# A graph layer's sum over edges: fp32 products replaced by three exact bf16 parts

### Which function is being tuned?

```python
gauss = jnp.exp(-0.5 * jnp.sum(diff * diff / (EPS + sigma[None] ** 2), axis=-1))
xj = x[src] @ g
msg = jnp.sum(xj.reshape(e, k, cout) * gauss[:, :, None], axis=1)   # k = 3, cout = 32
summed = jax.ops.segment_sum(msg, dst, num_segments=n)
```

### What does the change do?

`of4` moves to one PSUM tile (it was two SBUF buffers), and `mixed` to a PSUM bank that the end of the stage uses. Each value of `of4` is cut into three bf16 parts: ScalarE copies `of4` to bf16, VectorE subtracts that from `of4` in place, ScalarE copies the rest to bf16, and VectorE subtracts once more. `row1` becomes bf16. TensorE does three bf16 products for one fp32 product. Four of the 13 one-hots go to ScalarE, as relu(1 - |row - iota|), in two passes each. VectorE's products and the first sum are cut in other pieces. The order of VectorE's work in a step is now the mixing, the order for the next gathers, four one-hots, a subtraction, five one-hots, a subtraction.

```diff
-        mixed = sb("mixed", [P, HB, F])
-        of4 = [sb(f"of4{b}", [P, HB, 4, F]) for b in two]
-        row1 = [sb(f"row1{b}", [P, HB, TALL]) for b in two]
+        of4 = ps("of4", [P, HB, 4, F])
+        part = [[sb(f"part{b}{k}", [P, HB, 4, F], BF16) for k in range(3)] for b in two]
+        row1 = [sb(f"row1{b}", [P, HB, TALL], BF16) for b in two]
+        apart = sb("apart", [P, TALL])
+        by_dve = HB - 4
...
+        mixed = ps_turn[0][:].rearrange("p q c -> p (q c)")[:, 0:HB * F].rearrange("p (t f) -> p t f", f=F)
...
+                pieces = ((0, 4), (4, 8), (8, HB))
...
-                    for at, end in ((0, 5), (5, 9), (9, HB)):
+                    for at in range(0, HB, 3):
+                        end = min(at + 3, HB)
...
+                def one(step, b, turn, first=False, last_pair=False):
+                    if not first:
+                        dve.wait_ge(summed, step - 1)
+                        dve.wait_ge(parted, step)
+                    mix(step, b, turn)
+                    if not last_pair:
+                        index_of(step + 2, b)
+                    one_hots(step, b, range(by_dve // 2))
+                    dve.wait_ge(cut, step * 2 + 1)
+                    for at, end in pieces:
+                        here = nc.vector.tensor_sub(of4[:, at:end], of4[:, at:end], part[b][0][:, at:end])
+                    here.then_inc(rest, 1)
+                    one_hots(step, b, range(by_dve // 2, by_dve))
+                    ch.wait()
+                    dve.wait_ge(cut, step * 2 + 2)
+                    for at, end in pieces:
+                        here = nc.vector.tensor_sub(part[b][2][:, at:end], of4[:, at:end], part[b][1][:, at:end])
+                    here.then_inc(parted, 1)
...
-                        pe.wait_ge(ready, i * 2 + (b + 1))
+                        pe.wait_ge(parted, i * 2 + (b + 1))
+                        pe.wait_ge(hots, i * 8 + (4 * b + 4))
                         for j in range(HB):
-                            for k in two:
-                                last = nc.tensor.matmul(ps_sum[k][:], of4[b][:, j, :, :].rearrange("p k f -> p (k f)"),
-                                                        row1[b][:, j, k * COLS:(k + 1) * COLS], start=False, stop=False)
+                            for of in part[b]:
+                                for k in two:
+                                    last = nc.tensor.matmul(ps_sum[k][:], of[:, j, :, :].rearrange("p k f -> p (k f)"),
+                                                            row1[b][:, j, k * COLS:(k + 1) * COLS], start=False, stop=False)
...
+                def one_hots(step, b, js):
+                    for j in js:
+                        act.wait_ge(hots, step * 4 + (j - by_dve))
+                        nc.scalar.activation(apart[:], iota[:], ACT.Abs, bias=g.edge_row[:, bass.ds(step * HB + j, 1)], scale=-1.0).then_inc(aparts, 1)
+                        act.wait_ge(aparts, step * 4 + (j - by_dve + 1))
+                        nc.scalar.activation(row1[b][:, j, :], apart[:], ACT.Relu, bias=g.ones[:, 0:1], scale=-1.0).then_inc(hots, 1)
+                def one(step, b, first=False):
+                    if not first:
+                        act.wait_ge(summed, step - 1)
+                    one_hots(step, b, range(by_dve, by_dve + 2))
+                    act.wait_ge(ready, step + 1)
+                    nc.scalar.copy(part[b][0][:], of4[:]).then_inc(cut, 1)
+                    one_hots(step, b, range(by_dve + 2, HB))
+                    act.wait_ge(rest, step + 1)
+                    nc.scalar.copy(part[b][1][:], of4[:]).then_inc(cut, 1)
```

### Where does the old version spend its time?

One profiled execution on the slowest core, in us unless ns is written; L12 is line 12 of the kernel. 1 busy time (PEld: TensorE's weight loads), 2 busy tenths in 40 slices (PEclk: granted clock), 3 DMA queues, 4 the chain that ended last, 5 costly groups with the idle time before them and its releaser, 6 DMA issues. The chain is left out here.

```text
span 9274.7 us, 97520 instructions
## 1 busy us (share of the span) xinstructions
PE 5243.1 (57%) x31067; PEld 3575.6 (39%) x31067; DVE 4185.6 (45%) x10959; ACT 1709.4 (18%) x3033; POOL 4243.9 (46%) x4319
## 2 busy tenths in 40 slices
PE   4333335663666666666663558888881444444444
PEld 4333334552444444444441324444441333333333
DVE  6445444794444444444442115555552333333333
ACT  0111113582222222222220000000000111111111
POOL 3666662103444444444434225555545555555553
PEclk9999998896777777777776778889995666666666
DMA  3222210233111111113755451111111111111174
GB/s 69 59 65 62 62 56 21 88 158 85 33 30 34 34 33 30 34 35 31 32 52 149 150 192 28 28 29 28 29 27 17 14 14 13 14 13 14 14 14 12
DMA packets 388373, 441.47 MB, mean 48 GB/s; under 512 B 241123, under 2 KB 312240, under 8 KB 387901
## 3 DMA queue, kind: packets, MB, share of 16 engines
q0 software_dynamic: 137696, 130.26, 13.7%
q1 hardware_dynamic: 194073, 289.05, 9.8%
q10 hardware_dynamic: 56528, 21.19, 1.1%
HBM read 358.39 MB, written 82.34 MB: 48 GB/s over the span
## 5 line engine op out<-in xcount | busy, mean ns | idle before, releaser
L951 POOL DMA_INDIRECT at_far<-att_table,at_rec x1184 | 1171.1, 989 | 1818.5 <-DVE p_spread L1378 1055.2
L1539 POOL DMA_INDIRECT p_far<-table,p_rec x1184 | 1147.2, 969 | 1086.3 <-DMA p_shift<-shift_chunk 735.9
L1450 PE MATMUL at_bank<-p_outer,p_w 125*64 125x256 f32 x4736 | 1015.6, 471 | 708.0 <-issue 690.1
L2314 PE MATMUL g_l_ps_sum<-g_l_row,g_l_of 128*128 128x392 f32 x3224 | 1173.1, 521 | 231.7 <-issue 178.4
L1437 PE MATMUL p_ps_outer<-p_spread,p_basis 128*125 128x256 f32 x2368 | 793.8, 503 | 757.3 <-issue 365.3
L2236 POOL DMA_INDIRECT g_l_got<-table,g_l_index x806 | 784.7, 974 | 585.8 <-DVE g_l_index L2244 333.0
L534 POOL DMA_INDIRECT rec_r<-so_r_rec,so_r_place x806 | 810.8, 1006 | 467.2 <-DVE so_r_rec L453 236.1
L1450 PEld LDWEIGHTS at_bank<-p_outer,p_w 125*64 125x64 f32 x4736 | 494.8, 165 | 1216.7 <-issue 1114.8
L1437 PEld LDWEIGHTS p_ps_outer<-p_spread,p_basis 128*125 128x125 f32 x2368 | 570.7, 253 | 968.0 <-issue 590.8
L2314 PEld LDWEIGHTS g_l_ps_sum<-g_l_row,g_l_of 128*128 128x128 f32 x3224 | 643.4, 200 | 762.0 <-issue 308.0
L1378 DVE TENSOR_TENSOR p_spread<-p_far,mask_r 128x256 f32<-128x256 f32 x1184 | 419.1, 419 | 1128.2 <-remote 772.5
(11 more groups left out here) (472 smaller groups left out, 5790.2 us busy)
## 6 DMA issues: line engine op xcount, KB each, us to landing
adjacent<-ad_by_chunk SPq DMA_DIRECT2D x74, 800.0 KB, 3.3
so_r_row<-pad_src SPq DMA_DIRECT2D x62, 832.0 KB
g_l_counts<-adjacent SPq DMA_DIRECT2D x60, 800.0 KB
g_l1d_counts<-adjacent SPq DMA_DIRECT2D x59, 800.0 KB
so_r_low<-pad_lo_src SPq DMA_DIRECT2D x62, 416.0 KB
at_far<-att_table,at_rec POOLq DMA_INDIRECT x1184
p_far<-table,p_rec POOLq DMA_INDIRECT x1184
rec_r<-so_r_rec,so_r_place POOLq DMA_INDIRECT x806
```

The costliest lines, as they stand in the source:

```text
L951: pool.indirect_dma_start(out=far[b][:, t, :], out_offset=None, in_=g.att_table[:, :], in_offset=bass.IndirectOffsetOnAxis(ap=rec[b][:, t, ...
L1450: last = self.nc.tensor.matmul(to, self.w[:, f, :], self.outer[:, f, :], start=(f < self.G), stop=(f >= self.J - self.G))
L1539: pool.indirect_dma_start(out=sl.far[b][:, t, :], out_offset=None, in_=table[:, :], in_offset=bass.IndirectOffsetOnAxis(ap=sl.rec[b][:, t, ...
L2314: last = nc.tensor.matmul(ps_sum[k][:], of4[b][:, j, :, :].rearrange("p k f -> p (k f)"), row1[b][:, j, k * COLS:(k + 1) * COLS], start=Fa ...
```

### How long did it take before?

| what | us |
|---|---|
| time before, median of 3 runs | 9295.08 (9254.67 to 9299.53) |
| the profiled execution's own time | 9277.44 |
| its span in the trace | 9274.7 |
| first and last start of the sum's products | 5558.0 and 6943.1 |
| TensorE busy, whole span | 5243.1 (57%) |
| VectorE busy | 4185.6 (45%) |
| GpSimd busy | 4243.9 (46%) |
| ScalarE busy | 1709.4 (18%) |

### What did the forecast say?

TensorE was taken to bound the Gaussian layer's sum, at 22.3 us for each of 62 steps. After the change 19 us a step was assumed, with part of VectorE's pause remaining: 205 us less, 9090 us, range 8940 to 9310.

### Faster or slower?

Slower: a run takes 1.9% more time than it did.

The change makes the kernel slower: 9464.69 us (median of 8 runs) where the kernel before takes 9286.53 us (median of 8). The ratio of the times is 1.0193, 95% interval 1.0177 to 1.0208, so about 178 us more. The prediction was 9090 us with a range of 8940 to 9310 us.

The account below looks back on a forecast made before the run.

Parts of the forecast that it names:

- TensorE sets the pace, at 18.9 us a step: Gaussian layer's sum, about 22.3 us a step: TensorE, busy 18.9 us of each, seems to set the pace.
- Three parts cut TensorE's work: Gaussian layer's sum: with three bf16 products for one fp32 product, TensorE takes about 16 us a step, where 18.9.
- VectorE comes to 16 or 17 us a step, on a par with the gathers: Gaussian layer's sum: nine one-hots, two subtractions, mixing and waits for ScalarE's copies bring VectorE from 12.7 to 16 or 17 us.
- The gathers' 16.3 us: Gaussian layer's sum: GpSimd's 13 gathers a step, at 0.95 us plus 0.30 us of issue, take 16.3 us.
- The subtractions cost the expansion's time: VectorE's two added subtractions of 1664 elements a step: each estimated at the 2.1 us of the expansion's three pieces.
- ScalarE, estimated at 11 us: ScalarE's added four two-pass one-hots and two copies a step: about 11 us, mostly hidden.
- The 20 us pause before each pair, at the loop's edge, is only in part a wait for TensorE: VectorE idles some 20 us before each pair of steps, 420 us in the stage; only part looks like waiting for TensorE.
- The case for the other side: Loop-edge pause stays whole, VectorE's longer serial chain adds: 47.5 us a pair, kernel 9380 us; slower by over 0.5% 0.18.

Follow-up runs that it names:

- the run with 26 products a step: The changed kernel with the products of the second and third part left out, 26 in place of 78 a step: 9284.5 us, ratio 0.9908 to the kernel before.

### Why was the prediction wrong?

**The main cause.** Beside long rows of GpSimd's indirect gathers TensorE is held up: its products start only singly, and the signals that other engines wait for come late. In the changed kernel some 9 products take 21 us in each pair of steps, until 3.6 us after the pair's last gather. With 12 of 13 gathers left out the changed kernel took 8843.88 us, and with as many bytes ordered by SyncE 8816.33 us, where it takes 9464.69 (on chips whose times for the kernel before are within 1%). With 78 products a step, some 32 of the first step's are left when that is over. They and VectorE's start take 8.5 us before the next pair may begin, 2.7 of them because the clock has fallen to 1.2 GHz. So a pair went from 44.7 to 50.4 us on average. With the third part's products left out, 52 a step, none were left over and a pair took 43.7 us.

**"TensorE sets the pace, at 18.9 us a step" failed, and it was the main step.** The busy time was read as work, and no term of the sum stood for what the gathers do to TensorE. With 12 of 13 gathers left out TensorE did set the old kernel's pace: a step took 17.1 us, a pair 34.3 us. The other 10 us of its 44.7 were TensorE held up by the gathers. A step's busy time divided out of the stage can't tell the two apart. And since the end of a pair hung on the gathers' end, less work for TensorE could not shorten it: with products of 64 columns in place of 392 a pair still took 44.6 us.

**"Three parts cut TensorE's work" held.** The estimate was 16 us a step; with most gathers left out, the 78 products ran in 13.1 us, and the change gained 146 us (8843.88 against 8989.84 us for the old kernel with the same gathers left out).

**"VectorE comes to 16 or 17 us a step, on a par with the gathers" was near.** It measured 14.9 us. The gathers' 16.3 us held. The subtractions cost the expansion's time, as assumed, and ScalarE, estimated at 11 us, stayed hidden: 8 passes of 0.95 us and two copies of 1.5 us make 10.7 us.

**"The 20 us pause before each pair, at the loop's edge, is only in part a wait for TensorE" failed.** It was wholly one: TensorE's last product of the step started at 6199.83 us, its signal came at 6216.80 us and VectorE started at 6216.95. All 25 pauses that the trace before puts down to "remote", 420 us together, ended within 0.16 us of such a signal, 4.4 to 30 us after the start of its product. Nor do they belong to the loop's edge. Counted through VectorE's 62 steps, 13 of them with 204 us stand before the second step of the loop's body, as the one at 6216.95 does. The next two stand two and three steps later, in the middle of the body and at its edge:

```profile
6252.58 8.09 DVE L2248 TENSOR_SCALAR g_l_row<-g_l_iota,edge_row 128x784 f32<-128x784 f32 x13 [10.66 <-remote]
...
6285.12 7.08 DVE L2248 TENSOR_SCALAR g_l_row<-g_l_iota,edge_row 128x784 f32<-128x784 f32 x13 [19.41 <-remote]
```

The pauses are bound to the gathers, and the change kept those. The case for the other side, a pause that stays whole under a longer chain of VectorE's and a kernel at 9380 us, had the direction right but not the parts. Its pair of 47.5 us was 34 us of work and 13.5 us of pause; measured were 29.8 us of VectorE's work and 21.6 us of pause. It missed that TensorE would be held in the middle of a step and have 32 products left, which is the rest of the way to 9465.

**Where the two meet is open.** The Trainium skill's page "TensorE: Matmul & The Clock Gate", section "Architectural detail: the array is 16× 32×32, not 1× 128×128", gives TensorE a queue of 64 instructions. The traces neither show that this queue is what fills nor give one number: with 78 products a step 37 to 40 of 392 columns or 42 to 43 of 64 run at once in nearly all pairs, and 45 to 47 where a step has 52, each a weight load and a product, so 74 to 94 instructions. The Trainium skill's page "SBUF — State Buffer", section "Who interferes with whom", allows contention at SBUF's ports only for the pair that VectorE and GpSimd share, with TensorE's ports its own. The runs here show GpSimd's gathers holding TensorE up all the same, by 21 us a pair; where in the chip the two meet, no run here shows.

### What carries over to other kernels?

Before buying time from the engine that looks busiest, look at when it runs at full rate: a row of single operations at odd gaps beside another engine's batch can be a hold-up and not work, and then less work won't shorten it. Where GpSimd's indirect gathers run beside TensorE, count TensorE's products as well as its columns, and take most gathers out once as a test: here that turned a loss of 178 us into a gain of 146. A wait that the profile puts down to "remote" may be a signal that came late: set it beside the start of the last operation that should have raised it.

### What did the runs show of the hardware?

- Beside rows of 26 of GpSimd's indirect gathers, TensorE started 37 to 47 bf16 products in one row and then one every 1.4 to 2.8 us; 3.1 to 4.2 us after the last gather products followed one another again.
- The hold-up does not begin with the first gather: the changed kernel's products ran on until 15 to 17 us after it, the old kernel's fp32 products until 23 to 31 us after it.
- ScalarE's passes were as fast beside the gathers as without (949 ns), VectorE's one-hots somewhat slower (674 ns against 632 with most gathers left out).
- A product's signal came 0.34 to 0.51 us after the product's start with most gathers left out, and some 22 us after it beside the gathers in the run with 26 products a step.
- Transfers of the same size ordered by SyncE, 26 in 20.6 us, did nothing of the kind.
